# Two spacers of 64 bytes in SBUF: the first norm's transposes and the gelu output's parts start at byte 96 of 128 in place of byte 32

## What was changed

Two spacers of 64 bytes per partition are put in, one ahead of `nxT_hi` and one ahead of `h`; a third, ahead of `oT_hi`, brings the tiles behind it back to where they were, and the old spacer ahead of `n2T_hi` gets a name. No instruction, size or order changes. The tiles have these starting bytes modulo 128, counted from the sizes in the program (each tile rounded up to 32 bytes):

| tile | before | after |
|---|---|---|
| `nxT_hi`, `nxT_lo`, `qT`, `kT`, `v`, `sneg`, `mneg` | 32 | 96 |
| `prob`, `lsum`, `probT` | 96 | 32 |
| `rinv` | 32 | 96 |
| `oT_hi`, `oT_lo`, `x1` | 96 | 96 |
| `n2T_hi`, `n2T_lo` | 32 | 32 |
| `h`, `h_hi`, `h_lo`, `y` | 32 | 96 |
| the weights, `x_in`, `x_res`, `n2` | 0 | 0 |

```diff
@@ -77,6 +77,8 @@
         nx = sb("nx", [P, GG, D])
+
+        sb("phase_nxT", [P, 16])
         nxT_hi = sb("nxT_hi", [P, DC, T], F32R)
         nxT_lo = sb("nxT_lo", [P, DC, T], F32R)
         qT = sb("qT", [P, DC, T])
@@ -89,6 +91,7 @@
         probT = sb("probT", [P, GG, NH, P])
+        sb("phase_oT", [P, 16])
         oT_hi = sb("oT_hi", [P, GG, DC, P], F32R)
         oT_lo = sb("oT_lo", [P, GG, DC, P], F32R)
@@ -99,10 +102,10 @@
-        sb("offset", [P, 8])
+        sb("phase_n2T", [P, 8])
         n2T_hi = sb("n2T_hi", [P, DC, T], F32R)
         n2T_lo = sb("n2T_lo", [P, DC, T], F32R)
+        sb("phase_h", [P, 16])
         h = sb("h", [P, 2, 2, T])
         h_hi = sb("h_hi", [P, FC, T], F32R)
         h_lo = sb("h_lo", [P, FC, T], F32R)
```

## The computation

```python
nx = _ln(x, ln1_g, ln1_b)
q = (nx @ wq + bq).reshape(b, s, H, HD).transpose(0, 2, 1, 3)   # k and v alike
bias = jnp.where(adj_matrix > 0, 0.1 * edge_attr_matrix * adjf, -jnp.inf)[:, None]
scores = jnp.einsum('bhqd,bhkd->bhqk', q, k) / np.sqrt(HD) + bias
attn = jax.nn.softmax(scores, axis=-1)
out = jnp.einsum('bhqk,bhkd->bhqd', attn, v)
x1 = residual + (out @ wo + bo)
n2 = _ln(x1, ln2_g, ln2_b)
mlp = jax.nn.gelu(n2 @ w1 + b1, approximate=False) @ w2 + b2
return x1 + mlp
```

## Baseline

| | |
|---|---|
| time, median of 3 runs | 727.77 us |
| the profiled execution | 728.57 us, its span 726.7 us |
| granted clock of TensorE, mean | 0.998 |
| TensorE busy, 7,500 matmuls | 717.3 us |
| weight loads busy | 700.9 us (96%) |
| VectorE busy | 604.4 us (83%) |
| ScalarE busy | 487.8 us (67%) |
| GpSimd busy | 283.6 us (39%) |
| DMA, mean over the span | 46 GB/s |

### Its profile

The page is one execution under the profiler, slowest core; times in us unless marked ns, Lnnn a source line. Parts: engine busy times, 40 slices in busy tenths (PEclk is TensorE's granted clock), DMA queues, the critical chain, the costliest instruction groups (busy, mean ns, idle before and its releaser), DMA issues.

```text
span 726.7 us, 22087 instructions
## 1 busy us (share of the span) xinstructions
PE 717.3 (99%) x7500; PEld 700.9 (96%) x7500; DVE 604.4 (83%) x2161; ACT 487.8 (67%) x1575; POOL 283.6 (39%) x328
## 2 busy tenths in 40 slices
PE   9899999999999999999999999999999999999998
PEld 8789999999999999999999999999999999999997
DVE  4899888888787988878888787988878888777874
ACT  3687757776576776667776576775667676667731
POOL 1354444324444233444324444233443324443310
PEclk9999999999999999999999999999999999999999
DMA  9101111101111111111101111010111101111000
GB/s 288 40 23 38 53 52 52 37 24 41 51 51 51 35 37 29 51 51 51 35 19 47 51 51 51 27 45 29 51 51 51 29 22 51 37 38 31 18 15 30
DMA packets 37539, 33.23 MB, mean 46 GB/s; under 512 B 2304, under 2 KB 37120, under 8 KB 37504
## 3 DMA queue, kind: packets, MB, share of 16 engines
q1 hardware_dynamic: 36416, 31.74, 14.1%
q10 hardware_dynamic: 1088, 1.05, 0.4%
HBM read 24.39 MB, written 8.39 MB: 45 GB/s over the span
## 4 chain that ended last, share of the span: by engine, by line
PE 94%; DVE 2%; DMA 1%; SPq 1%; issue 1%; POOL 0%; ACT 0%; DVEq 0%; POOLq 0%; ACTq 0%
PE step L157 30%; PE mlp L162 25%; PE att L360 7%; PE mix L162 6%; PE mix L157 6%; PE att L162 6%; PE att L351 5%; PE mix L371 4%; PE step L387 3%; PE step L325 2%; DMA x_in<-in_x_dram 1%; SPq L188 1%; DVE sneg L792 1%; POOL prob L263 0%; PE mlp L411 0%
## 5 line engine op out<-in xcount | busy, mean ns | idle before, releaser
L263 POOL TENSOR_TENSOR prob<-prob,rinv 128x512 f32<-128x512 f32 x128 | 130.5, 1040 | 374.9 <-DVE rinv L799 374.9
L645 ACT ACTIVATE prob<-sneg,mneg 128x128 f32<-128x128 f32 x512 | 198.3, 391 | 4.6 <-DVE mneg L792 3.1
L162 PE MATMUL mlp<-w_lo,h_hi 128*128 128x256 f32 x512 | 146.3, 286 | 0.0
L162 PE MATMUL mlp<-w_hi,h_hi 128*128 128x256 f32 x512 | 143.8, 281 | 0.0
L162 PE MATMUL mlp<-w_hi,h_lo 128*128 128x256 f32 x512 | 143.8, 281 | 0.0
L637 ACT ACTIVATE h<-step,bias_col 128x256 f32<-128x256 f32 x192 | 78.9, 473 | 81.9 <-DVE h_lo L741 45.1
L792 DVE CUSTOM_DVE_ANT_0 sneg<-att,edge_bias 128x128 f32<-128x128 f32 x512 | 114.8, 287 | 0.3 <-issue 0.2
L741 DVE TENSOR_TENSOR h_lo<-h,h_hi 128x512 fp32r<-128x512 f32 x128 | 99.3, 776 | 12.8
L157 PE MATMUL step<-n2T_hi,w_lo 128*128 128x256 f32 x384 | 109.8, 286 | 0.0
L157 PE MATMUL step<-n2T_lo,w_hi 128*128 128x256 f32 x384 | 107.3, 279 | 0.0
L157 PE MATMUL step<-n2T_hi,w_hi 128*128 128x256 f32 x384 | 107.1, 279 | 0.0
(11 more groups left out here) (115 smaller groups left out, 1917.6 us busy)
## 6 DMA issues: line engine op xcount, KB each, us to landing
x_in<-in_x_dram SPq DMA_DIRECT2D x32, 256.0 KB, 2.6
x_res<-in_x_dram SPq DMA_DIRECT2D x32, 256.0 KB, 2.6
out_dram<-y SPq DMA_DIRECT2D x32, 256.0 KB, 2.1
adj_in<-in_adj_dram SPq DMA_DIRECT2D x32, 128.0 KB, 2.4
w_raw<-in_L_gnn_w_dram SPq DMA_DIRECT2D x2, 1024.0 KB, 11.3
wq_raw<-in_L_gnn_wq_dram ACTq DMA_DIRECT2D x1, 256.0 KB, 3.9
wk_raw<-in_L_gnn_wk_dram ACTq DMA_DIRECT2D x1, 256.0 KB, 4.1
wv_raw<-in_L_gnn_wv_dram ACTq DMA_DIRECT2D x1, 256.0 KB, 5.9
```

Of the source, the lines that this page charges most:

```text
L162: mm = nc.tensor.matmul(psum, l, r[:, k, :], start=first and t == 0, stop=last and t == 2, skip_group_check=skip)
L263: pool.tensor_tensor(prob[:, j, heads, :], prob[:, j, heads, :], rinv[:, j, heads].unsqueeze(2).to_broadcast([P, 4, P]), ALU.mult).then_in ...
L645: e = act.activation(prob[:, j, hh, :], sneg[:, j, hh, :], ACT.Exp, bias=mneg[:, j, hh:hh + 1], scale=-1.0, accum_out=lsum[:, j, hh:hh + 1])
```

## Forecast, written ahead of the run

TensorE was taken to bound the kernel from end to end. Gains of 1.3 us in the second MLP product and 0.6 in v made 1.9, two thirds counted: 727.8 - 1.3 = 726.5 us, range 721 to 730 us.

## Measured

About level: a run takes 0.22% less time than it did.

The changed kernel takes 726.55 us (median of 10 runs, 726.05 to 727.39), the kernel before 728.44 us beside it (10 runs); the ratio is 0.9978 with the interval 0.9969 to 0.9987. By the ratio that is 1.6 us, with an interval from 0.9 to 2.3 us; the two medians differ by 1.9 us.

What follows compares the result with a forecast made beforehand.

Steps and rivals of the forecast that it cites:

- TensorE sets the time: Whole kernel: TensorE holds 94% of the chain that ended last, so only faster or slower operand reads by matmuls move the time.
- VectorE's low part of h: VectorE operation taking 776 ns, against 684 on a weight starting at byte 0; may shorten, but its consumer does not wait.
- The price of a matmul follows from the start of its own operand: 256-column matmuls: an operand's starting byte makes at most some 2%; moved stationaries might come to oT's 117.5 ns.
- The second MLP product would gain 0.8 ns per matmul and v 1.7: At oT's price, 1,536 matmuls of the second MLP product gain 1.3 us and 384 of v gain 0.6 us.
- 1.9 was reckoned and 1.3 counted: Gains of the second MLP product and v make 1.9 us together; some two thirds, 1.3 us, went into the forecast.
- the third that was written off: Part of the 1.9 us gain left out as rounding of rows to 0.01 us, leaving 1.3 us.
- Nothing else would move in the likeliest case: The forecast time counts gains only for the second MLP product and v, with no term for any other product.
- the way to the other side: Byte 96 is dearer for streaming operands, by 1.7 ns per matmul: 732.4 us; slower by over 0.2% had chance 0.16.
- Its sum of 4.6 us: Loss if 768 matmuls of q and k, 384 of v and 1,536 of the second MLP product each lost 1.7 ns.
- 727.8 us: Time of the kernel before that the forecast started from, less 1.3 us.
- Faster by over 0.2% and within 0.2%: Two outcomes for the whole kernel's time, each given chance 0.42.

## Review

### Why the prediction was right in time and wrong in its reason

The main cause of the measured 0.22% is this: in this kernel's stream of matmuls without gaps, the spacing of a 256-column matmul depends on the distance between the start of the operand that is loaded and that of the operand that is streamed, modulo 256 bytes: mostly 116.7 ns at 224 (117.8 in some groups), 117.3 to 118.7 at 96, 118.3 at 32, 120.0 at 160 and at 0. The spacers changed this distance in all five products of a slot, the steady stretch of work for one pair of graphs. The second MLP product went from 32 to 224, v from 160 to 224, the output projection from 96 to 224; q and k went from 96 to 32 and the first MLP product from 224 to 96. A slot gained 115 ns on the first three and lost 67 on the other two: 47 ns of 21.84 us net with the rest, 1.5 us in 32 slots, against 1.6 us measured. The split is read from the matmuls' starts. An estimate from the spacings above puts the net gain anywhere from 4 to 121 ns with 116.7 at 224, and with 117.8 in some groups not even its sign is sure; so the distances explain the parts, and the size of the sum is measured and not derived. That the distance is the cause, and not an operand's own place, is shown by the changed kernel with every tile 32 bytes later, whose slot stays at 21.793 us. The period of 256 is shown by the kernel before with the activations' tiles from nxT on 128 bytes later: 21.90 to 21.98 us were forecast and 21.946 measured (0.56% slower), where a period of 128 asked for no change. With all five products put at distance 224 the slot was the shortest, 21.747 us. The clock took no part: it was granted at 1.00 through the steady state of all these kernels.

Point by point:

- TensorE sets the time, and what the other engines gain is off the path: held. VectorE's low part of h did not shorten either (776 ns before, 778 after), and blocks of 48 matmuls with the other engines done still took 5.46 to 5.76 us by the place of their operands.
- The price of a matmul follows from the start of its own operand, so that h and nxT at byte 96 of 128 come to the price of oT at byte 96: this is the step that failed. With h alone at byte 96 its 24 matmuls took 2.85 us, longer than the 2.84 at byte 32, and the kernel did not become faster (ratio 1.0008, 0.9997 to 1.0018). oT's 117.5 ns was a price of distance 96, not of byte 96, and it fell to 116.7 with the change though oT stands at byte 96 of 128 in both.
- The second MLP product would gain 0.8 ns per matmul and v 1.7: too small. They gained 1.4 (68 ns / 48) and 2.8 (34 / 12), 3.3 us in 32 slots where 1.9 was reckoned and 1.3 counted. Not even the third that was written off was rounding.
- Nothing else would move in the likeliest case: missed. q and k lost 0.9 ns each (22 / 24), 0.7 us in all; a loss on streaming operands is what the prediction named as the way to the other side, at 1.7 ns. Its sum of 4.6 us for that counted v and the second MLP product as well, but there nxT and h are loaded and not streamed, so by its own reason only the 768 matmuls of q and k belonged in it, 1.3 us. The first MLP product lost 1.4 us, the output projection gained 0.4. The prediction left these two out, and modulo 128 n2T and oT had not moved; the first two spacers had moved both by 128 bytes.
- 726.5 us forecast, 726.55 measured: the gain that was set too low and the losses that were left out cancelled, 3.7 us of gains less 2.1 of losses, where 1.3 us net had been counted. The forecast also started from 727.8 us, where ten runs put the kernel before at 728.44. That the two times agree to 0.1 us is luck. Faster by over 0.2% and within 0.2% had been given equal chances, and the measured 0.13 to 0.31% does not tell them apart.

The Trainium skill (TensorE: Matmul & The Clock Gate, "Step-by-step: what each phase is for") states that TensorE has two independent read ports into SBUF, so that loading the next operand takes no read bandwidth from the running matmul. If so, the place of one against the other should not matter; here the trace disagrees, with 5.46 to 5.76 us for 48 matmuls that differ only in where their operands start, and the measurement decides.

### What to carry to other kernels

Where the chain is matmuls without a gap, as here, move tiles by 32 or 64 bytes and read each group's length over its number of matmuls; judge the two operands of a product together, by their distance modulo 256, and note that a spacer moves every tile behind it. An operand that is loaded in one product and streamed in another (here nxT, in v and in q and k) can't be best in both unless its partners are moved as well; with the weights moved too, all five products came to 224 and the kernel to ratio 0.9967 (0.9957 to 0.9978). Do not judge such a change by its halves: here the gelu output's spacer alone was no gain (ratio 1.0008), the two ahead of nxT and oT alone a loss of 0.5%, and the whole a gain of 0.22%.

### What the runs showed of the hardware that was not expected

- TensorE's matmuls fall into rhythms, which in the changed kernel repeat within 1 ns in every slot. At distance 224 the spacing is 117, 117, 116 ns in turn, or 120, 113, 116, 117 or 118 with the same mean of 116.7, or 116, 118, 119, 116, 119, 119 with a mean of 117.8. At 160 it is 125, 116, 123, 118, 121, 117 (mean 120.0). At distance 0 it settles at 120 each time in three blocks and is 120, 124, 118, 117, 121 (mean 120.0) in the fourth. The granted clock was 1.00 while the blocks ran, the level of 2.4 GHz.
- The distance does not fix the rhythm. At distance 96 groups ran at 117.3 or at 118.7 ns, with h alone moved even within one slot for the same product (2.85 us / 24 and 1.41 / 12). In that kernel q and k behind it went from 2.82 to 2.85 us with their own operands unmoved, which fits a group taking something over from the one ahead. This is why sums from the table are good to some 50 ns per slot and not better, as with all products at 224 (93 ns gained of 140 forecast, with two groups of 12 in the rhythm of 117.8 ns). What picks the rhythm was not settled.
- One block, loaded at byte 64 and streamed at 0, took 5.46 us, 113.3 ns per matmul in its even part, 3% under the best of the others; another at the same distance (96 and 32) took 5.66. Why only one of them found the faster rhythm was not tried, nor whether a kernel can hold it; it was one execution.
- Where in the chip the two reads meet is not shown by any of this; only that their distance bears on the spacing, with no other engine at work.
